# A transformer kernel on 8 cores: codebook gathers with at most two in flight

### Which function is being tuned?

```python
def _L0_ffn_ref(x, codebook, idx_gate, idx_up, idx_down):
    # codebook (8192, 8) f32; idx_gate, idx_up (1376, 64) i32; idx_down (512, 172) i32
    def _dequant(codebook, idx):
        return codebook[idx].reshape(idx.shape[0], -1)
    Wg = _dequant(codebook, idx_gate)
    Wu = _dequant(codebook, idx_up)
    Wd = _dequant(codebook, idx_down)
    g = jnp.einsum('bsh,ih->bsi', x, Wg)
    u = jnp.einsum('bsh,ih->bsi', x, Wu)
    h = jax.nn.silu(g) * u
    return jnp.einsum('bsi,hi->bsh', h, Wd)

x = L0_attn_hidden_states            # (2, 512, 512)
x = _layernorm(x + _L0_attn_ref(x, w_q, w_k, w_v, w_o))
x = _layernorm(x + _L0_ffn_ref(x, codebook, idx_gate, idx_up, idx_down))
x = _layernorm(x + _L1_attn_ref(x, qkv_w, out_w, gate_w, norm_w))
x = _layernorm(x + _L1_ffn_ref(x, w_gate, w_up, w_down, scales))
```

### What does the change do?

The gathers are numbered through all tiles, and gather n now counts on semaphore n modulo 2 instead of the one of its tile. Before gather n (from n = 2 on), GpSimd waits until gather n - 2 and all earlier ones of that semaphore have landed. TensorE waits on both semaphores before a tile's transposes, for the count of all gathers up to the end of that tile.

```diff
--- before.py
+++ after.py
@@ -930,7 +930,8 @@
         bits_no = numbers(b_plan, ("B",))
         blocks = all_blocks()
         block_no = {(k, t, i): j for j, (k, t, i, _, _) in enumerate(blocks)}
-        gathered = [sem(f"b_gathered{i}") for i in range(RING)]
+        IN_FLIGHT = 2
+        gathered = [sem(f"b_gathered{i}") for i in range(IN_FLIGHT)]
         codes_loaded = [sem(f"b_codes_loaded{i}") for i in range(CODES_RING)]
         b = sems("b", "book_loaded book_high book_split entries_loaded less_row hot off hot_act cand_made bits half found "
                       "c3 c2 c1 c0 turned gate_turned w_high w_ready g_made u_made silu inner h_high h_ready "
@@ -1017,11 +1018,15 @@
                     pool.wait_ge(b["gate_turned"], t - RING + 1)
                 m = ff_rows(t)
                 for c in range(N_CODES):
-                    keep_pace(pool, t * N_CODES + c)
+                    n = t * N_CODES + c
+                    keep_pace(pool, n)
+                    if n >= IN_FLIGHT:
+
+                        pool.wait_ge(gathered[n % IN_FLIGHT], 16 * (n // IN_FLIGHT))
                     at = c * CODE
                     pool.indirect_dma_start(fetched(t)[0:m, at:at + CODE], None, codebook,
                                             bass.IndirectOffsetOnAxis(ap=codes_at[0:m, t, c:c + 1], axis=0)
-                                            ).then_inc(gathered[t % RING], 16)
+                                            ).then_inc(gathered[n % IN_FLIGHT], 16)
 
         def b_sync(sp):
             sp.wait_ge(codes["stored"], CODE_PARTS * 16)
@@ -1074,7 +1079,8 @@
                     if t:
 
                         pe.wait_ge(b["down_out"], t * TILES)
-                    pe.wait_ge(gathered[t % RING], 16 * N_CODES * (t // RING + 1))
+                    for landed in gathered:
+                        pe.wait_ge(landed, 16 * N_CODES // IN_FLIGHT * (t + 1))
                     for i in range(KB):
                         op = pe.transpose(work_bank(step)[:, i * P:(i + 1) * P], fetched(t)[:, i * P:(i + 1) * P],
                                           identity[:])
```

### What does the profiler show before the change?

One profiled execution on the slowest core, in us unless ns is written; L12 is line 12 of the kernel. 1 busy time (PEld: TensorE's weight loads), 2 busy tenths in 40 slices (PEclk: granted clock), 3 DMA queues, 4 the chain that ended last, 5 costly groups with the idle time before them and its releaser, 6 DMA issues.

```text
span 1705.9 us, 28233 instructions; the slowest of 8 cores (1611.4 to 1705.9 us)
## 1 busy us (share of the span) xinstructions
PE 1561.9 (92%) x10556; PEld 1428.2 (84%) x10556; DVE 1206.0 (71%) x2212; ACT 1071.8 (63%) x1701; POOL 909.9 (53%) x774
## 2 busy tenths in 40 slices
PE   6899999999889998989898999989897999999987
PEld 5787888887889898889898989889895888888885
DVE  4677767676667777777776777777776477776766
ACT  3554454455666666776766666766764677767765
POOL 2455555555566667666666666666502345555520
PEclk9999999999999999999999999999998999999988
DMA  5122222211322222222222222222220544454543
GB/s 138 21 52 71 71 67 65 51 17 28 100 53 63 55 53 65 53 54 64 53 61 57 53 53 65 53 63 54 52 87 7 179 149 148 149 149 149 154 155 107
DMA packets 102216, 133.80 MB, mean 78 GB/s; under 512 B 27104, under 2 KB 70112, under 8 KB 102080
## 3 DMA queue, kind: packets, MB, share of 16 engines
q1 hardware_dynamic: 79552, 129.12, 24.2%
q0 software_dynamic: 22528, 2.86, 6.0%
HBM read 131.31 MB, written 0.62 MB: 77 GB/s over the span
## 4 chain that ended last, share of the span: by engine, by line
PE 75%; DVE 11%; ACT 7%; issue 5%; another core or an unknown queue 1%; DMA 1%; SPq 0%; ACTq 0%; DVEq 0%
PE banks L1065 36%; PE bank L462 6%; PE bank L464 6%; PE bank L463 6%; PE banks L462 5%; PE banks L463 5%; PE banks L464 5%; DVE plain_b L1255 2%; PE banks L715 2%; DVE plain_c L1646 2%; DVE banks L1241 1%; PE bank L1423 1%; DVE plain_c L1643 1%; PE bank L1093 1%; ACT L1541 1%
## 5 line engine op out<-in xcount | busy, mean ns | idle before, releaser
L1022 POOL DMA_INDIRECT a_rows<-in_codebook_dram,codes_at x576 | 603.9, 1048 | 412.6 <-PE bank L464 149.7
L1065 PE MATMUL banks<-rounded_b 128*128 128x256 f32 x5568 | 704.7, 286 | 3.9 <-ACT rounded_b L1164 3.0
L1065 PEld LDWEIGHTS banks<-rounded_b 128*128 128x128 f32 x5568 | 687.6, 193 | 10.8 <-issue 4.9
L1241 DVE COPY_PREDICATED banks<-plain_b,banks 128x512 f32<-128x512 int32 x348 | 242.4, 697 | 199.6 <-PE banks L1065 153.6
L1174 ACT ACTIVATE plain_b<-banks 128x512 f32<-128x512 f32 x348 | 208.2, 598 | 232.1 <-DVE banks L1241 136.0
L468 POOL TENSOR_TENSOR rounded_cl<-plain_cw,rounded_cw 128x1024 fp32r<-128x1024 f32 x64 | 164.5, 2590 | 248.9 <-ACT rounded_cw L1411 248.9
L1255 DVE COPY_PREDICATED plain_b<-plain_b 128x1024 f32<-128x1024 int32 (+3 forms) x352 | 249.6, 709 | 1.7
L1164 ACT ACTIVATE rounded_b<-fp_b,one 128x1024 fp32r<-128x1024 f16 x174 | 198.9, 1143 | 0.1
L1156 ACT ACTIVATE fp_b<-fp_b,less_row 128x1024 f16<-128x1024 f16 x174 | 198.4, 1140 | 0.0
L1022 POOL DMA_INDIRECT early_b<-in_codebook_dram,codes_at x128 | 140.8, 1100 | 68.9 <-PE banks L1065 38.4
L1230 DVE TENSOR_SCALAR rounded_b<-fp_b,row_number 128x1024 fp32r<-128x1024 f16 x174 | 131.7, 757 | 1.4 <-PE bank L464 1.4
(11 more groups left out here) (202 smaller groups left out, 2971.4 us busy)
## 6 DMA issues: line engine op xcount, KB each, us to landing
fp_b<-code_rows_dram SPq DMA_DIRECT2D x87, 512.0 KB
a_rows<-in_codebook_dram,codes_at POOLq DMA_INDIRECT x576
plain_a<-in_w_q_dram SPq DMA_DIRECT2D x8, 1024.0 KB
plain_a<-in_w_o_dram SPq DMA_DIRECT2D x8, 1024.0 KB
plain_cw<-in_l_k_dram SPq DMA_DIRECT2D x16, 512.0 KB, 6.0
plain_cw<-in_l_v_dram SPq DMA_DIRECT2D x16, 512.0 KB, 4.2
plain_cw<-in_l_q_dram SPq DMA_DIRECT2D x16, 512.0 KB, 4.3
plain_cw<-in_l_g_dram SPq DMA_DIRECT2D x16, 512.0 KB, 4.1
```

What stands on the lines that cost most here:

```text
L1022: pool.indirect_dma_start(fetched(t)[0:m, at:at + CODE], None, codebook, bass.IndirectOffsetOnAxis(ap=codes_at[0:m, t, c:c + 1], axis=0)). ...
L1065: op = pe.matmul(candidates(n)[:, strip, :], row_hot[:, m % HOT_RING, blk, at:at + P], part[:, blk, :], start=blk == 0 and i == 0, stop=bl ...
L1241: dve.copy_predicated(candidates(n)[:, :, 0:half], mask[:, LEVELS - 1, first + at:first + at + STRIPS].unsqueeze(2).to_broadcast([P, STRIP ...
```

### How fast was the old version?

| what | value |
|---|---|
| time, median of 3 runs (lowest to highest) | 1706.54 us (1698.92 to 1714.82) |
| time of the profiled execution, its slowest core's span | 1707.7 us, 1705.9 us |
| spans of the 8 cores | 1611.4 to 1705.9 us |
| busy on the slowest core: TensorE, VectorE, ScalarE, GpSimd | 92%, 71%, 63%, 53% |
| share of TensorE in the chain that ended last | 75% |
| software queue (the gathers) | 22528 packets, 2.86 MB, 6.0% of 16 engines' span |
| hardware queue (all other loads) | 79552 packets, 129.12 MB, 24.2% |
| gathers: number, first and last start | 704, 17.4 and 1227.7 us |

### What was predicted before the run?

The prediction took TensorE, busy for 92% of the span, to bound the kernel. With 48 us of slack absorbing later gathers and nothing removed, the path changed by 0 us: 1706 us, range 1692 to 1724.

### Faster or slower?

Slower: a run takes 7.1% more time than it did.

| what | before | after |
|---|---|---|
| time, median | 1710.68 us (4 runs) | 1845.16 us (4 runs; 1825.25 and 1825.36 the two lowest) |
| ratio, 95% interval | 1 | 1.0707 (1.0644 to 1.0771): slower |
| span of the profiled execution, slowest core | 1705.9 us | 1823.4 us |
| median span of cores 0 to 3, of cores 4 to 7 | 1682.8, 1619.6 us | 1800.9, 1796.6 us |
| mean granted TensorE clock, core 3 | 0.979 | 0.939 |

Cores 0 to 3 are one die of the chip, cores 4 to 7 the other. The median of after holds executions disturbed on one die; the ratio leaves them out. Two things stand in the table: every core is slower, and the two dies, 63 us apart before, are now level. Core 4 lost 175 us, core 3 only 117 us.

The account below looks back on a forecast made before the run.

Parts of the forecast that it names:

- TensorE bounds the kernel, its work stays the same, and the landing L gives a floor of L/2 per gather: TensorE, busy 92% of the span, gets no added instruction; waiting for gather n-2 limits the stream to one gather every L/2.
- The data have moved 2.0 us after the start: In a quiet stretch, one gather starting at 30.53 us had moved its data within 2.0 us.
- Up to half a microsecond more for the signal: Added to each gather's landing after its data has moved: up to half a microsecond for the signal.
- Up to 0.5 us more where the 512 KB loads of codes share the engines: A guess, added to a landing where loads of codes share the DMA engines: up to 0.5 us, making L 2.3 to 3.0 us.
- L/2 is what the stream takes: Stream of gathers on GpSimd: L of 2.3 to 3.0 us means 1.15 to 1.5 us per gather.
- The last tile has 48 us of slack, so up to 1.79 us per gather do no harm: Last gather starts at 1227.7 us, its tile is transposed at 1275.6 us; TensorE is served in time below 1.79 us average distance.
- Nothing on the path is removed: The change removes nothing from the path, so no gain: 1706 us; faster by over 1% had chance 0.05.
- The strongest way to slower: Under eight cores' load a landing takes 3.8 us, TensorE waits about 79 us, time 1786 us; all of slower had 0.14.

### Why was the prediction wrong?

The main cause of the slowdown: with two in flight the stream of gathers can't go faster than two per landing. It fell from 1.59 to 1.90 us per gather on a core whose TensorE needs a gather every 1.65 us, the backlog grew through attention and the codebook stage, and TensorE then waited for the last four tiles, 153.5 us on core 3 and 164.6 us on core 4. With four in flight, and every wait still in place, it waited 0 us, and the time was that of before (ratio 1.0016, 0.9969 to 1.0063). The prediction had this cap, but took a landing for 2.3 to 3.0 us where about 3.5 us were measured, and so put the waiting at nothing.

Point by point:

- *TensorE bounds the kernel, its work stays the same, and the landing L gives a floor of L/2 per gather.* Right. With three in flight the ratio was 1.0061, and one core of eight waited, 15.9 us.
- *The data have moved 2.0 us after the start.* Right in the quiet: the median to the last packet was 2.01 us.
- *Up to half a microsecond more for the signal.* This is the first step that failed. From the last packet to the start of the waiting gather it was 1.09 us. About half of that is the way the wait is placed: with two waits before one gather, the one of the landing was compiled into an instruction of its own. With the two waits in the other order it was 0.59 us, and TensorE's waits fell from 161.0 and 153.5 us to 66.5 and 75.3 us on the two cores of that run whose attention ran as fast as on an undisturbed die (cores 2 and 3). The Trainium skill, page "Perfetto Trace Analysis", section "Identifying Dependency Chains", says that an instruction that waits on several engines may get EventSemaphore instructions ahead of it; the compiled program agrees (708 on GpSimd in the changed kernel, 13 before), and these runs put the price at 0.5 us, where such a wait really blocks.
- *Up to 0.5 us more where the 512 KB loads of codes share the engines.* Failed: while the other loads ran, the last packet came after 3.6 us in the first half of the codebook stage and 4.6 us in attention instead of 2.0 us. That took the mean to 2.45 us, and a landing with its release to about 3.5 us, where the prediction had 2.3 to 3.0 us. With the codes' loads cut to an eighth, TensorE's waits fell from 164.6 to 97.3 us on core 4; with that and the other order of waits they were 0. The trace of the kernel before showed it already: the mean to the last packet was 2.61 us on its core 4, and the prediction took its 2.0 us from one gather in a quiet stretch.
- *L/2 is what the stream takes.* Failed in part. 3.5 us over two is 1.77 us, but the stream took 1.90 to 1.96 us. It also stands at its pace waits (the waits that tie gathers to TensorE's progress), but how much of the difference they make is not shown: with two in flight and no pace the stream took 1.76 us on core 4, where a landing of 2.63 us to the last packet and 0.59 us to the release, both in that run, gives 1.61 us by L/2.
- *The last tile has 48 us of slack, so up to 1.79 us per gather do no harm.* Failed: this was read on core 3 alone, the slowest one, whose TensorE was itself held up. On core 4 the last tile was needed at 1181 us, not 1276 us, that is every 1.65 us.
- *Nothing on the path is removed.* Failed, to the other side. In the kernel before, the gathers hold up the other engines of one die: with only one gather in sixteen from the sixth tile on, that die's tiles took 71.8 us instead of 78.5 us, and the kernel 1654.5 us (ratio 0.9722). The changed kernel gave time back there: core 3 reached the seventh tile's transposes at 951.8 us instead of 996.7 us, 45 us earlier (31 us of them at the first tile already, 492.3 us instead of 523.5 us), before the waits for gathers ate it. From there to the last tile it took 441.6 us instead of 278.9 us, 153.5 us of waits and 9 us more, at a granted clock of 0.87 and then 0.77 instead of 1.00; the rest of the kernel took as long as before. 153.5 + 9 - 45 is the 117 us by which its span grew. That the sparser stream is what gave the 45 us back is not shown: with the two waits in the other order the gathers of that die were sparser than before too (1.85 us apart on one core), and it lost time.
- *The strongest way to slower: 3.8 us, 1.9 us per gather, 79 us of waiting, 1786 us.* It had the right mechanism and, with 3.8 us for the measured 3.5 us, nearly the right rate, at a chance of 0.14 for all of slower. Its waiting was half of what came on core 3: the last tile came at 1393 us and not at 1355 us, and TensorE, no longer held up, would have been there at 1240 us (1393.4 less 153.5 us of waits) and not at 1276 us.

The Trainium skill, page "DMA: Bandwidth & Descriptors", section "Anatomy of one DMA — SWDGE (gpsimd) path", gives a DMA from GpSimd a fixed cost of about 2.0 us, most of it after the last byte. The trace of these gathers differs: 2.0 us pass until the last packet has moved, and 0.59 us from there to the start of a gather that waits for it.

What stays open: by what way gathers hold up the other engines, why on one die only, what in the changed kernel freed that die, and why it lost more (1721 to 1795 us, before 1657 to 1718 us) when the landing's wait rode on the gather. No run took that apart.

### What carries over to other kernels?

Before limiting transfers in flight, divide the whole time from one's start to the start of what it releases by the depth, with the landing under load and the half microsecond that a blocking wait cost here when it stood alone ahead of the transfer, and compare it with the rate that the fastest core needs, not the slowest. Slack read on a held-up core is no slack. Where a run shows a difference between dies, look at each die by itself: a time of the slowest core can be the difference of two large effects.

### What did the runs show of the hardware that was not expected?

- A gather of 128 times 32 bytes took 2.0 us to its last packet and 2.6 us to the start of a gather waiting for it; 3.15 us where that wait was an instruction of its own.
- Gathers issued without the pace on all cores brought the engines of one die almost to a stop (TensorE of core 3 busy for 6.2 of 100 us, at most one instruction per gather), while the other die ran on undisturbed (core 4, the same stretch: 100 of 100 us). With no gather starting, core 3's TensorE was busy for 100 of 100 us again.
- Of the four depths run, no limit and four cost no core a wait for gathers, three cost one core of eight 15.9 us, and two cost every core 153 to 194 us.
